# A feed-forward's gated product kept in PSUM, and second queries split by two engines

**Profiler page.** How to read it: one execution, slowest core, us unless ns; L and a number is a source line. 1 busy time by engine, 2 the same in 40 slices (tenths; PEclk the granted TensorE clock), 3 DMA queues, 4 the chain that set the end, 5 groups by cost and what they waited for, 6 DMA issues and landing times.

```text
span 1338.4 us, 20826 instructions
## 1 busy us (share of the span) xinstructions
PE 1205.9 (90%) x7400; PEld 683.9 (51%) x7400; DVE 784.3 (59%) x1173; ACT 507.1 (38%) x699; POOL 353.3 (26%) x201
## 2 busy tenths in 40 slices
PE   5685889989999899998999899998999989999988
PEld 4342345654555535555446545555455554566436
DVE  7666543577345772568635783467825686356832
ACT  1131343325532264223633255322652236332572
POOL 3183870191004700074000910047000740000000
PEclk9796589999999989999999999999999999999999
DMA  8989504472226704265044822267042650448124
GB/s 297 295 328 293 146 3 110 146 205 77 56 59 178 227 22 111 96 159 174 10 104 144 206 78 56 60 178 226 23 110 96 163 169 4 110 142 195 63 111 173
DMA packets 81058, 180.91 MB, mean 135 GB/s; under 512 B 14468, under 2 KB 54356, under 8 KB 71284
## 3 DMA queue, kind: packets, MB, share of 16 engines
q1 hardware_dynamic: 70864, 161.56, 41.6%
q10 hardware_dynamic: 8832, 13.91, 3.2%
q0 software_dynamic: 1280, 4.20, 0.9%
HBM read 106.41 MB, written 21.14 MB: 95 GB/s over the span
## 4 chain that ended last, share of the span: by engine, by line
PE 67%; DVE 8%; DMA 7%; issue 6%; POOL 5%; SPq 3%; ACT 3%; DVEq 0%; ACTq 0%; POOLq 0%
PE psum L1197 9%; PE psum L968 8%; PE psum L1148 7%; DVE max L869 5%; PE psum L1008 4%; PE psum L974 4%; PE psum L1102 4%; PE psum L986 4%; PE psum L1010 3%; PE psum L1009 3%; PE psum L1184 3%; PE psum L1113 3%; PE psum L1065 3%; PE psum L997 2%; SPq L426 2%
## 5 line engine op out<-in xcount | busy, mean ns | idle before, releaser
L869 DVE TENSOR_REDUCE max<-psum 128x1 f32<-128x512 f32 x512 | 325.5, 681 | 76.2 <-PE psum L1148 74.4
L705 ACT ACTIVATE probs<-psum 128x1024 f32<-128x1024 f32 x256 | 247.9, 1022 | 169.2 <-PE psum L1184 168.1
L1148 PE MATMUL psum<-k,q 52*128 52x512 f32 x512 | 205.9, 518 | 60.3 <-DVE max L869 29.0
L1148 PEld LDWEIGHTS psum<-k,q 52*128 52x128 f32 x512 | 87.3, 199 | 197.9 <-DVE max L869 128.0
L561 POOL TENSOR_TENSOR h<-h_in,tap 128x1024 f32<-128x1024 f32 x7 | 13.3, 1899 | 610.0 <-DVE low L772 610.0
L1197 PE MATMUL psum<-probs,v 128*32 128x512 f32 x1024 | 143.4, 633 | 0.4 <-ACT probs L705 0.3
L791 DVE TENSOR_TENSOR stack<-probs,stack 128x512 fp32r<-128x512 f32 x64 | 87.7, 1370 | 70.8 <-ACT stack L617 70.7
L1184 PE MATMUL psum<-q,k 54*128 54x512 f32 x512 | 116.7, 453 | 12.1 <-ACT probs L705 7.4
L571 POOL TENSOR_TENSOR h<-h,products 128x1024 f32<-128x1024 f32 x49 | 122.3, 2496 | 3.8
L770 DVE CAST high<-low 128x1024 fp32r<-128x1024 f32 x32 | 25.7, 802 | 148.8 <-ACT low L592 121.0
L968 PE MATMUL psum<-h,qkv_w 128*128 128x256 f32 x448 | 105.9, 390 | 4.2 <-POOL h L571 4.2
(11 more groups left out here) (112 smaller groups left out, 1638.1 us busy)
## 6 DMA issues: line engine op xcount, KB each, us to landing
stack<-wd_sorted SPq DMA_DIRECT2D x64, 1024.0 KB, 5.5
stack<-high SPq DMA_DIRECT2D x128, 128.0 KB, 2.4
stack<-low SPq DMA_DIRECT2D x64, 128.0 KB, 2.4
q<-high SPq DMA_DIRECT2D x128, 64.0 KB, 4.6
k<-high SPq DMA_DIRECT2D x128, 64.0 KB, 2.8
h_in<-in_x_lanes SPq DMA_DIRECT2D x9, 512.0 KB, 3.9
x<-in_x_rows SPq DMA_DIRECT2D x8, 512.0 KB, 5.5
x_scratch<-x SPq DMA_DIRECT2D x8, 512.0 KB, 3.5
```

What stands on the lines that cost most here:

```text
L705: nc.scalar.activation(probs[:, u // 2 % 2, u % 2 * 2:u % 2 * 2 + 2, :], psum[:, 2 + u % 2 * 2:4 + u % 2 * 2, :], ACT.Exp)\
L869: nc.vector.reduce_max(max2[:, g, e, i, t:t + 1], psum[:, bank, :], AX_X).then_inc(S["s2_max"], 1)
L1148: nc.tensor.matmul(psum[:, banks[s], :], r(q2[rows, g, i, t * P:(t + 1) * P]), r(k2[rows, g, i, :]), start=True, stop=True).then_inc(S["s2 ...
```

**Old kernel.**

- time, median of 3: 1337.95 us (1337.68 to 1340.76)
- the profiled execution: 1340.31 us, span 1338.4 us
- TensorE busy: 1205.9 us (90%), granted clock 0.958 on the mean
- VectorE, ScalarE, GpSimd busy: 784.3, 507.1, 353.3 us
- low part of the gated product (L791): 64 instructions, 87.7 us, mean 1370 ns
- maxima of the second scores (L869): 512 instructions, 325.5 us, mean 681 ns
- one full batch's stretch 427.6 to 476.0 us: TensorE 43.64, VectorE 37.21, ScalarE 14.30, GpSimd 34.22 us busy of 48.40
- closing feed, one step (starts of L997): 1322.50, 1326.51; ScalarE's rounding (L617) starts 1329.32, VectorE's low part (L791) 1329.99 for 0.69 us; the last of the twelve down products is issued at 1330.20 (first half's six at 1327.57 to 1328.84)

**Computes.**

```python
x = x + attn(conv(x, cond[:, None, :], b), qkv_w, qkv_b, out_w, out_b, slopes)
# second attention, on x as (B, C=256, T=512)
Q, K, V = (heads(einsum('oc,bct->bto', W, x)) for W in (Wq, Wk, Wv))
att = einsum('bhqd,bhkd->bhqk', Q, K) * (1.0 / sqrt(Dh)) + b[0]
att = softmax(att * m + (1.0 - m) * NEG_INF)
y = transpose(att @ V)
# feed-forward; gate_w, up_w, down_w are splines sampled from control points
gate = einsum('bsh,ih->bsi', y, gate_w)        # i = 2048
up = einsum('bsh,ih->bsi', y, up_w)
inter = silu(gate) * up
x = x + einsum('bsi,hi->bsh', inter, down_w)
```

**Patch.** ScalarE's silu goes to a tile of its own, `gate`, and VectorE's product is written over the up half in PSUM; rounding and low part read it there. There is one such product at a time, so gate and up of the next step wait for the low part of this one (they waited for the product before). In a batch a step's twelve down products are issued together, where the second six were issued one step later. ScalarE rounds before it copies the moments of a later step, where it rounded after. For the second queries ScalarE writes the rounded high part from PSUM, and VectorE makes the low part from the bank and the high part in one instruction for each half; ScalarE wrote the full value before, and VectorE made both parts from it. The keys keep their way, under their own semaphores.

```diff
-        inter = halves[:, 0:1024].rearrange("p (i g n) -> p i g n", i=2, g=2)
+        gate = halves[:, 0:512].rearrange("p (g n) -> p g n", g=2)
+        inter = psum[:, GU_BANK:GU_BANK + 2, L:2 * L]
@@ SyncE
                 def stacks2(g):
-                    for off, stack, blocks in ((0, q2, QUERY_BLOCKS), (1024, k2, KEY_BLOCKS)):
+                    for off, stack, blocks, made_high, made_low, parts in (
+                            (0, q2, QUERY_BLOCKS, "q2_high", "q2_low", LT), (1024, k2, KEY_BLOCKS, "k2_high", "k2_low", 1)):
                         if g == 0:
-                            wait("high2", 1 + off // 1024)
+                            wait(made_high, parts)
                         for blk, is_low in blocks:
                             if g == 0 and is_low:
-                                wait("low2", 1 + off // 1024)
+                                wait(made_low, parts)
@@ GpSimd
-                wait("low2", 2)
+                wait("k2_low", 1)
@@ ScalarE
             def silu(b, n):
                 act.wait_ge(S["gu_ready"], fed(b, "gu_ready", n + 1))
-                if n >= 2:
-                    act.wait_ge(S["inter_low"], fed(b, "inter_low", n - 1))
-                nc.scalar.activation(inter[:, n % 2], psum[:, GU_BANK:GU_BANK + 2, 0:L], ACT.Silu)\
+                if n:
+                    act.wait_ge(S["inter_out"], fed(b, "inter_out", n))
+                nc.scalar.activation(gate[:], psum[:, GU_BANK:GU_BANK + 2, 0:L], ACT.Silu)\
                     .then_inc(S["silu_out"], 1)
 
             def inter_rounded(b, n):
                 act.wait_ge(S["inter_out"], fed(b, "inter_out", n + 1))
                 if n >= 2:
                     act.wait_ge(S["down_step"], fed(b, "down_step", n - 1))
-                nc.scalar.activation(r(inter_h[:, n % 2]), inter[:, n % 2], ACT.Copy).then_inc(S["inter_high"], 1)
+                nc.scalar.activation(r(inter_h[:, n % 2]), inter, ACT.Copy).then_inc(S["inter_high"], 1)
 
             def feed(b):
 
                 for n in range(NT - 1):
                     silu(b, n + 1)
+                    inter_rounded(b, n + 1)
                     for m in range(AHEAD if n == 0 else n + AHEAD + 1, min(n + AHEAD + 2, NT)):
                         z_copy(b, m)
-                    inter_rounded(b, n + 1)
...
-                    nc.scalar.activation(low[:, t * D:(t + 1) * D], psum[:, Q2_BANKS[t], :], ACT.Identity, scale=SCALE2)\
-                        .then_inc(S["q2_out"], 1)
+                    nc.scalar.activation(r(high[:, t * D:(t + 1) * D]), psum[:, Q2_BANKS[t], :], ACT.Copy, scale=SCALE2)\
+                        .then_inc(S["q2_high"], 1)
@@ VectorE
             def gated(b, n):
                 dve.wait_ge(S["silu_out"], fed(b, "silu_out", n + 1))
-                nc.vector.tensor_tensor(inter[:, n % 2], psum[:, GU_BANK:GU_BANK + 2, L:2 * L], inter[:, n % 2],
-                                        ALU.mult).then_inc(S["inter_out"], 1)
+                nc.vector.tensor_tensor(inter, inter, gate[:], ALU.mult).then_inc(S["inter_out"], 1)
 
             def rest(b, n):
                 dve.wait_ge(S["inter_high"], fed(b, "inter_high", n + 1))
-                nc.vector.tensor_tensor(r(inter_l[:, n % 2]), inter[:, n % 2], inter_h[:, n % 2], ALU.subtract)\
+                nc.vector.tensor_tensor(r(inter_l[:, n % 2]), inter, inter_h[:, n % 2], ALU.subtract)\
                     .then_inc(S["inter_low"], 1)
...
                 wait("mask_loaded", 48)
-                wait("q2_out", LT)
-                split(b, 0, "high2", "low2")
+                for t in range(LT):
+                    cols = slice(t * D, (t + 1) * D)
+                    wait("q2_high", t + 1)
+                    nc.vector.scalar_tensor_tensor(out=low[:, cols], in0=psum[:, Q2_BANKS[t], :], scalar=SCALE2,
+                                                   in1=high[:, cols], op0=ALU.mult, op1=ALU.subtract)\
+                        .then_inc(S["q2_low"], 1)
...
                 wait("k2_out", LT)
-                split(b, 1, "high2", "low2")
+                split(b, 1, "k2_high", "k2_low", 1)
@@ TensorE
             def gate_up(b, n):
                 pe.wait_ge(S["z_out"], fed(b, "z_out", n + 1))
                 if n:
-                    pe.wait_ge(S["inter_out"], fed(b, "inter_out", n))
+                    pe.wait_ge(S["inter_low"], fed(b, "inter_low", n))
...
                     if n >= LT:
-                        wait("q2_out", n - LT + 1)
+                        wait("q2_low", n - LT + 1)
...
                         if not first:
-                            pe.wait_ge(S["inter_out"], fed(b, "inter_out", NT))
+                            pe.wait_ge(S["inter_low"], fed(b, "inter_low", NT))
...
-                    if not first and n:
-                        down(b, n - 1, 1)
                     if not first:
                         down(b, n, 0)
+                        if n + 1 < NT:
+                            down(b, n, 1)
```

More of the change, by code:

```diff
@@ L135 @@
     "proj_ready": LT, "x1_out": LT, "x1_stored": 16,
-    "q2_ready": LT, "k2_ready": LT, "q2_out": LT, "k2_out": LT, "high2": 2, "low2": 2,
+    "q2_ready": LT, "k2_ready": LT, "q2_high": LT, "q2_low": LT, "k2_out": LT, "k2_high": 1, "k2_low": 1,
     "v2_ready": CT, "v2_out": CT, "aug_step": 3, "aug_high": 1, "aug_low": 1, "aug_rows": 64,
@@ L767, in _, with split @@
                     .then_inc(alibi_done, 1)
-            def split(b, half, high_sem, low_sem):
+            def split(b, half, high_sem, low_sem, count):
                 cols = slice(half * 1024, (half + 1) * 1024)
                 nc.vector.tensor_copy(high[:, cols].bitcast(F32R), low[:, cols]).then_inc(S[high_sem], 1)
-                dve.wait_ge(S[high_sem], at(b, high_sem, half + 1))
+                dve.wait_ge(S[high_sem], at(b, high_sem, count))
                 nc.vector.tensor_tensor(low[:, cols], low[:, cols], high[:, cols], ALU.subtract)\
@@ L776, in split1 @@
                 dve.wait_ge(S["qk1_out"], at(b, "qk1_out", 4 * half + 4))
-                split(b, half, "high1", "low1")
+                split(b, half, "high1", "low1", half + 1)
             def values1(b, t):
```

**Predicted.** TensorE was taken to set the pace, with gaps from score waits and the keys' low part. 1338 us less 28 (seven batches at 4.0) plus 1 in the closing feed gave 1311, leaned to 1310; range 1299 to 1325.

**Effect.** Change in run time: -1.6%.

The kernel after took 1316.71 us (median of four, 1312.44 to 1319.81) where the kernel before took 1337.82 us beside it; the ratio is 0.9842, 95% interval 0.9801 to 0.9883, so it is 21 us faster. In a second, later set of five it took 1313.03 us, ratio 0.9819 (0.9791 to 0.9847). The forecast was 1310 us, between 1299 and 1325. An execution of the slower state is left out of a ratio (one in this study, 1318.4 us of the kernel before with only the twelve down products put together), and a ratio is not exactly that of the two medians.

The account below looks back on a forecast made before the run.

Parts of the forecast that it names:

- the contention and its cure: Interleaved feed-forward: low part's two SBUF operands meet GpSimd's convolution, up to 2.76 us; product in PSUM removes 2.84 us waits.
- gate and up wait unseen in the batches: Batch steps: about 2.6 us of chain plus three maxima of 0.68 fit a 5.7 us step, so the wait stays hidden.
- strongest way to be wrong: All 56 steps: gate and up wait 0.8 us each for the low part, adding 45 us, about 1355 us; slower given 0.04.
- the closing feed: Closing feed: gate and up wait for the low part about 0.2 us, seven times, so 1 us is lost.
- the filled wait: Before the first scores: six down products, about 1.4 us of work, fill the 1.65 us wait for the keys' low part.
- the queries do nothing: Ahead of first scores: query splitting shortens, but the transfer hardly starts earlier because SyncE is still issuing others.
- one mechanism for the gain: Interleaved stretch: PSUM product alone removes the 2.84 us score waits; the products' new order only fills a wait, 1.4 us.
- seven batches with contention: The change acts in seven of eight batches, 4.0 us each, 28 us in all.
- the gain per batch: Each of seven batches: 4.2 us saved, less perhaps 0.2 us in the second exponentials, leaving 4.0 us.
- The saving in the steps: Steps behind the first scores: score waits of 0.80, 1.24 and 0.80 us for the maxima go, 2.84 us a batch.

**Why the time fell by 21 us, and what the prediction had right.**

The main cause: in the kernel before, VectorE's low part of the gated product took up to 2.76 us instead of 0.69 while GpSimd's convolution ran, and it started just when the next maxima were due, so scores waited for their banks. The change removes this in two ways at once. With the convolution cut to 8 columns the low part took 0.69 us in all 64 cases, and the six middle batches fell from 938.5 to 907.4 us. With the product moved to PSUM and the down products left as they were the kernel took 1312.7 us, with the product in SBUF and the twelve down products of a step put together 1306.9 us (both with ScalarE's rounding moved ahead of its copies, which by itself carries little: the twelve products without it took 1310.1 us), with both and the queries' part 1316.7 and in a second set 1313.0 us, against 1337.9 us. Scores waited 29.0 us for the maxima before, and 12.1 to 12.4 us with the small convolution, with either part and in the first profile with both. Either part does the whole of it. Of the 31 us that the small convolution gave in the six batches about 8 are, as an estimate from the granted clock in windows of 5 us, fewer stretches at TensorE's lower clock and not waits; the other kernels have such a share too (12 of 30 us with the product in PSUM), and why is not shown.

**Right: the contention and its cure.** The prediction took the two SBUF operands as the reason for the long cases and the one-PSUM form as quiet; after the change the line lay between 668 and 695 ns. "SBUF — State Buffer" of the Trainium skill, section "Who interferes with whom", says that a VectorE instruction with two SBUF inputs contends with a GpSimd instruction that reads SBUF, and one with at most one SBUF input does not; the traces agree, 2761 ns at most in the one form and 695 ns in the other.

**Right: gate and up wait unseen in the batches.** The prediction named as its strongest way to be wrong that gate and up now wait for the low part, and counted on that staying hidden. TensorE's waits for the low part were six, 3.0 us in all, every one in the closing feed.

**Right: the filled wait.** The wait of 1.65 us ahead of the first scores was to take up six down products; 0.33 us of it was left.

**Right: the queries do nothing.** The prediction held that SyncE would still be issuing other transfers when the queries are split. VectorE had their low part ready at 417.34 us, and SyncE issued it at 420.75. The kernel before with that part alone had a ratio of 1.0006 (0.9985 to 1.0028).

**Incomplete: one mechanism for the gain.** The prediction credited the products' new order only with the filled wait, 1.4 us a batch. Its larger effect is that ScalarE's rounding no longer waits for down products of an earlier step. The low part then starts about 3.8 us into a step of 5.65 us and has idle time behind it: with the twelve products together and the product in SBUF it took 2.30 us in the batch that was read and up to 2.89 us elsewhere, yet the steps of that batch were 5.64 and 5.66 us; apart from waits for weights one step in the six batches, behind the 2.89 us, was longer, 6.07. This did not change the sum, because the two cures overlap, but by the same reasoning the kernel with the twelve products together and the product in SBUF was expected at 1328 us, 21 us over what it took.

**Wrong: seven batches with contention.** The prediction multiplied by seven. The last batch has no next one to convolve, so there are six with contention; its steps were already 5.65 us before. The last batch gained nothing: from its first scores to the closing feed's first gate and up it took 86.42 us before and 86.39 us after. It has six down products fewer behind its first scores, about 1.4 us, and a wait of 1.35 us for weights that was not there before.

**Right in size partly by luck: the gain per batch.** It was put at 4.0 us, of which 2.84 us were waits of scores for maxima and 1.4 us the filled wait. Measured were 4.0 us in the first profile (938.5 to 914.7 us for six batches) and 6.2 us in the second of the same kernel (901.3). The terms moved against each other. The saving in the steps was undersized: five steps took 27.24 us instead of 31.47, so 4.2 us and not 2.84, as they also shortened beyond the visible waits. Against it stood a cost that was not foreseen at all: down products reach their weights sooner than SyncE, which had them behind twelve other transfers. Waits for weights came to 2.0 us a batch in the first profile, 2.88 us the longest. 4.2 and 1.3 less 2.0 are 3.5 us; the 0.5 us that are left are about what the clock gave (an estimate: 15.3 us lost to it in the six batches before, 11.9 after). With the weights issued 4.2 us earlier the kernel took 1303.8 us.

**Mis-sized: the closing feed.** It was put at 1 us and was 4.3 us. The later steps cost 0.28 us each, near the 0.2 assumed. The miss is step 1, where gate and up wait 2.01 us for a low part with no down products to fill the time; the granted clock was 0.66 from 1275 to 1280 us, right behind it, and two steps took 2.94 us more. In the run with the weights earlier the same wait, 2.00 us, came without the lower clock and cost 1.71 us. With a second pair of banks there and nothing else the stretch behind the last batch's first scores took 127.8 us instead of 133.1. With the second pair of banks on top of the earlier weights the kernel took 1298.0 us (ratio 0.9699, 0.9670 to 0.9728), the best of this study and 40 us under the kernel before.

So 27 us were forecast, 28 less 1 in the closing feed, and 21 to 25 us came. In the first profile 6.6 us of it were missing: one batch too many in the count (4.0 us) and the closing feed (3.3 us), less 1.0 us gained ahead of batch 1, account for all but 0.3 us. At a line of 2% for calling a kernel faster, the two measured ratios, 1.6 and 1.8% under 1, are "the same", to which the prediction gave 0.08, and 0.88 to faster; its 1310 us lay just beyond that line.

What stays open: how the 11.5 us between two profiles of the same kernel (1318.0 and 1306.5 us) divide between the clock and the weight transfers. In the six batches they differ by 13.4 us; the estimate of the time lost to the lower clock differs by 10.2 us (11.9 and 1.7), and the matmuls' waits for weights by 5.9 us (11.9 and 6.1), which together is more than there is to explain. Why the clock fell more often in the one than in the other is open too.

**What to carry to other kernels.**

A long instruction costs by when it starts: before moving an operand to escape contention, ask whether an earlier start puts it into idle time, as here, where either cure gave the whole gain and both together gave no more. Divide the span into stretches before believing a sum that came out right: here a gain per batch was met because an unforeseen cost took back what had been undersized. When a pipeline step shortens, look at once at what feeds it from another queue; the new limit was the place of two transfers in SyncE's order. A second buffer that is given up in the steady part must be checked in the parts that have nothing to fill the wait.

**What the runs showed of the hardware.**

One wait of about 3 us on TensorE was paid for a second time. In the kernel after, TensorE waited 2.88 us for weights until 910.07 us, and the down products behind it started 0.43 us apart from 910.73 to 913.72, then 0.23 us again:

```profile
910.07 0.50 PE L1013 MATMUL psum<-stack 128*128 128x512 f32 x1 [2.88 <-DMA stack<-wd_sorted]
...
910.73 0.63 PE L1015 MATMUL psum<-stack 128*128 128x512 f32 x1
...
911.58 0.63 PE L1014 MATMUL psum<-stack 128*128 128x512 f32 x1
912.01 0.63 PE L1015 MATMUL psum<-stack 128*128 128x512 f32 x1
...
914.05 0.40 PE L1014 MATMUL psum<-stack 128*128 128x512 f32 x1
914.28 0.40 PE L1015 MATMUL psum<-stack 128*128 128x512 f32 x1
```

The windows of the same stretch (window, its length, busy us and instructions of PE, PEld, DVE, ACT, POOL, granted clock, DMA share, GB/s) show the clock: 1.00 is the upper of its two levels, 2.4 GHz, and a mean of 0.66 says that it was at the lower, 1.2 GHz, for about two thirds of the last window:

```profile
905.00:910.00 5.00, 2.19 (x15) 1.34 (x13) 4.24 (x7) 2.03 (x3) 0.70 (x1) 1.00 0.96 371
910.00:915.00 5.00, 4.93 (x15) 3.61 (x15) 0.00 (x0) 0.65 (x2) 1.18 (x1) 0.66 0.44 175
```

Seven starts 0.2 us further apart and two 0.1 us further are about 1.6 us, on top of the wait. Such stretches are not bound to one place, nor to one length of wait: two profiles of the same kernel had 8 and 3 of them, a wait of 2.06 us at 1062.33 us had none behind it (granted clock 1.00 from 1060 to 1075 us), and the one of 2.01 us in the closing feed had; in the kernel before it was 0.85 and 0.81 from 850 to 860 us, where no wait in the 10 us before was longer than 1.11 us. That is a large part of why its times ran from 1308.3 to 1319.8 us, the two executions that were profiled. Two kernels that differ by one idle part could lie 8 us apart in their medians; timing such kernels on one chip and splitting the span into stretches keeps this from being read as an effect of the change.
